# First two chunks of a mixing layer back to back, and a new order in attention's last step

**Profiler page.** The page is one execution under the profiler, slowest core; times in us unless marked ns, Lnnn a source line. Parts: engine busy times, 40 slices in busy tenths (PEclk is TensorE's granted clock), DMA queues, the critical chain, the costliest instruction groups (busy, mean ns, idle before and its releaser), DMA issues. The chain is left out here.

```text
span 1598.6 us, 46975 instructions
## 1 busy us (share of the span) xinstructions
PE 1497.0 (94%) x16866; PEld 1144.6 (72%) x16866; DVE 1403.0 (88%) x3860; ACT 1323.6 (83%) x2442; POOL 1134.8 (71%) x909
## 2 busy tenths in 40 slices
PE   5999978899999999999999999999999999889998
PEld 4888745577777677766767776766677777678887
DVE  6999669999999999999999999999999999857885
ACT  5999668888888888888888888888888878759996
POOL 4665367778787887877787878787887777623443
PEclk8999999999999999999999999999999999989999
DMA  5242248899999999999999999999999998962331
GB/s 214 93 126 93 90 80 140 166 173 174 181 176 175 170 172 174 182 172 179 171 173 172 168 180 178 177 173 179 168 168 169 177 162 159 174 162 85 107 107 67
DMA packets 729886, 247.94 MB, mean 155 GB/s; under 512 B 689588, under 2 KB 716472, under 8 KB 729656
## 3 DMA queue, kind: packets, MB, share of 16 engines
q1 hardware_dynamic: 711816, 228.93, 75.6%
q10 hardware_dynamic: 17840, 16.00, 3.7%
HBM read 47.73 MB, written 25.17 MB: 46 GB/s over the span
## 5 line engine op out<-in xcount | busy, mean ns | idle before, releaser
L1502 ACT ACTIVATE at_prob<-at_prob,at_top 128x256 f32<-128x256 f32 (+1 forms) x1024 | 428.3, 491 | 20.0 <-DVE at_top L1338 17.7
L1338 DVE CUSTOM_DVE_ANT_0 at_prob<-banks,at_masks,pre_s_scale 128x256 f32<-128x256 f32 (+1 forms) x1024 | 421.0, 471 | 26.5 <-PE banks L1778 10.1
L1350 DVE TENSOR_TENSOR at_halves<-at_prob,at_halves 128x1024 f16<-128x1024 f32 (+1 forms) x256 | 333.1, 1301 | 4.4 <-ACT at_halves L1511 4.3
L1663 PE MATMUL banks<-at_xt,pre_w_h 128*128 128x512 f16 x1024 | 298.2, 384 | 7.5 <-ACT at_v_l L1530 4.7
L1778 PE MATMUL banks<-at_kt,at_qt 32*128 32x256 f32 (+1 forms) x4096 | 252.4, 382 | 45.1 <-POOL at_qt L1240 20.5
L1778 PEld LDWEIGHTS banks<-at_kt,at_qt 32*128 32x128 f32 x4096 | 197.7, 186 | 106.7 <-issue 102.1
L1511 ACT ACTIVATE at_halves<-at_prob 128x1024 f16<-128x1024 f32 (+1 forms) x256 | 263.4, 1029 | 6.1
L1734 PE MATMUL banks<-at_v_h,at_pt 128*128 128x65 f16 x1984 | 208.7, 195 | 11.6 <-DMA at_pt<-at_halves 7.6
L1220 POOL TENSOR_TENSOR at_q_by<-at_q_first,at_tables 128x512 f32<-128x512 f32 x128 | 174.6, 1368 | 63.0 <-DVE at_halves L1350 61.0
L1230 POOL TENSOR_TENSOR at_kt<-at_k_by 128x512 f32<-128x512 f32 x128 | 171.7, 1341 | 64.6 <-DVE at_halves L1350 61.8
L1734 PEld LDWEIGHTS banks<-at_v_h,at_pt 128*128 128x128 f16 x1984 | 182.4, 98 | 46.3 <-issue 25.2
(11 more groups left out here) (124 smaller groups left out, 3311.8 us busy)
## 6 DMA issues: line engine op xcount, KB each, us to landing
f_x<-in_x SPq DMA_DIRECT2D x16, 512.0 KB, 3.6
x_after_ffn<-f_x SPq DMA_DIRECT2D x16, 512.0 KB, 2.6
f_x<-x_after_attention SPq DMA_DIRECT2D x16, 512.0 KB, 4.5
out_x<-f_x SPq DMA_DIRECT2D x16, 512.0 KB, 3.0
at_x_res<-x_after_ffn ACTq DMA_DIRECT2D x61, 128.0 KB, 2.8
x_after_attention<-at_x_res ACTq DMA_DIRECT2D x58, 128.0 KB, 1.9
at_x_ln<-x_after_ffn SPq DMA_DIRECT2D x32, 128.0 KB, 3.0
at_tables<-in_cos SPq DMA_DIRECT2D x16, 256.0 KB, 3.6
```

Source lines behind the costliest of these rows:

```text
L1338: last = nc.vector.tensor_tensor_reduce(out=prob[:, n % 2, h, low:2 * P], in0=s_ps[:, h, n % 2 * 2 * P + low:(n % 2 + 1) * 2 * P], in1=mas ...
L1350: nc.vector.tensor_tensor(parts[:, 1, :, :], prob[:, n % 2, :, keys_from(t, b):2 * P], parts[:, 0, :, :], ALU.subtract).then_inc(p_low, 1)
L1502: last = nc.scalar.activation(at, at, ACT.Exp, bias=top[:, n % 2, h:h + 1], scale=-1.0)
L1663: last = nc.tensor.matmul(pr_ps[:, half, :].rearrange("p (b t) -> p b t", b=SB), w[wp][:, k, at:at + P], xt[:, r, :, xp, k, :], start=n == ...
```

**Old kernel.**

- median of 3 runs: 1597.86 us (1597.71 to 1599.3)
- profiled execution: 1600.48 us, span 1598.6 us
- TensorE busy: 1497.0 us (94% of the span)
- VectorE busy: 1403.0 us (88%)
- ScalarE busy: 1323.6 us (83%)
- GpSimd busy: 1134.8 us (71%)

**Task.**

```python
x = x + attn_a(layernorm(x))        # every token of a batch gets one row: (W @ ln(x)[:, 1] + b)
x = x + ffn(layernorm(x))
x = x + attn_b(layernorm(x))        # 16 heads of 64, banded over 128-blocks
x = x + ffn(layernorm(x))

def ffn(x, W_r, W_k, W_v, mu_r, mu_k):
    x_prev = shift_by_one_token(x)
    xr = mu_r * x + (1.0 - mu_r) * x_prev
    xk = mu_k * x + (1.0 - mu_k) * x_prev
    r = sigmoid(xr @ W_r.T)
    k_act = square(relu(xk @ W_k.T))
    return r * (k_act @ W_v.T)
```

**Change tried.** In the head, VectorE rather than GpSimd adds the broadcast row to chunk 1, and takes chunk 1's moments before the low part of the weights and the three other broadcast rows. ScalarE normalizes chunk 1 before it rounds chunk 0's high parts, and makes chunk 1's shifted copies before chunk 0's relu. TensorE transposes chunk 1 before the keys of chunk 0, and VectorE mixes chunk 1 before the moments of chunk 3. In attention's last step the output product moves ahead of two value products, the next layer's moments move behind the maxima, its shift behind a context, and the low part of its keys ahead of the last context and of the mixing for receptance; ScalarE rounds the last context before receptance's high part.

```diff
         def take(c, h):
-            if real(c) and c > 0:
+            if real(c) and c > 1:
...
-        def first_take():
-            dve.wait_ge(moved[0], loads(0))
+        def first_take(c):
+            dve.wait_ge(moved[c], loads(c))
...
         def step(c):
             if value is not None and c == -2:
+                first_take(1)
                 shift_of(0)
+                moments(1)
                 weights_low()
                 for b in range(1, BATCH):
                     value_of(b)
-                moments(1)
             elif value is not None and c == -1:
+                shift_of(1)
                 mixed(0, R, 0)
                 mixed(0, K, 1)
                 mixed(0, K, 0)
                 mixed(0, R, 1)
-                shift_of(1)
                 low_of(0, K)
                 low_of(0, R)
                 moments(2)
+            elif value is not None and c == 0:
+                mixed(1, R, 0)
+                mixed(1, K, 1)
+                mixed(1, K, 0)
+                mixed(1, R, 1)
+                shift_of(2)
+                moments(3)
...
         def opening(residual):
-            low_of(0, K)
             low_of(0, R)
...
     def scalar(act_e):
...
                 square_of(c, 1)
                 square_of(c, 0)
-                if c == -1:
-                    high_of(0, K)
-                    high_of(0, R)
                 normalize(c + 2, 0)
                 normalize(c + 2, 1)
-                if c != -1:
-                    high_of(c + 1, K)
-                    high_of(c + 1, R)
+                high_of(c + 1, K)
+                high_of(c + 1, R)
...
-                relu_of(c + 1, 1)
-                behind_of(c + 2, R, 0)
-                relu_of(c + 1, 0)
+                if c == -1:
+                    behind_of(1, R, 0)
+                    relu_of(0, 1)
+                    relu_of(0, 0)
+                else:
+                    relu_of(c + 1, 1)
+                    behind_of(c + 2, R, 0)
+                    relu_of(c + 1, 0)
...
             high_of(0, K)
+            context_high()
             high_of(0, R)
-            context_high()
...
     def tensor(pe):
...
             values(c - 1, 0)
-            if value is not None and c == 0:
-                keys_of(0, 1)
-                keys_of(0, 0)
-                transposes(1, 1)
-                transposes(1, 0)
-                receptance(0, 0)
-                receptance(0, 1)
-            elif value is not None:
+            if value is not None:
                 transposes(c + 1, 1)
                 transposes(c + 1, 0)
                 values(c - 1, 1)
...
-        def last_step(next_moments, next_shift, next_keys_mixed, next_receptance_mixed):
+        def last_step(next_moments, next_shift, next_keys_mixed, next_keys_low, next_receptance_mixed):
             t = STEPS - 1
-            next_moments(0)
             tops(t, 0)
             tops(t, 1)
             context(t - 1, 1)
...
             tops(t, 3)
             context(t - 1, 3)
+            next_moments(0)
             p_low_of(t, 2)
+            context(t, 0)
             next_shift(0)
-            context(t, 0)
             p_low_of(t, 3)
             context(t, 1)
             residual(t - 5)
             next_keys_mixed()
             context(t, 2)
+            next_keys_low()
+            context(t, 3)
             next_receptance_mixed()
-            context(t, 3)
...
             scores(t, 1)
             values_product(t - 1, 2)
+            output(t - 5)
             values_product(t - 1, 3)
             values_product(t, 0)
-            output(t - 5)
             values_product(t, 1)
             next_transposes()
             output(t - 4)
```

More of the change, by code:

```diff
@@ L324, in take @@
         def take(c, h):
-            if real(c) and c > 0:
+            if real(c) and c > 1:
                 pool.wait_ge(moved[c % SLOTS], loads(c))
                 pool.wait_ge(vb_made, c // CPB + 1)
-                if c == 1:
-                    pool.wait_ge(valued, done(0, 1, 2))
+                if c == 2:
+                    pool.wait_ge(valued, done(1, 1, 2))
                 row = vb[:, c // CPB, :].unsqueeze(1).broadcast_to([P, 2, C])
@@ L362, in value_of @@
                                     ALU.add).then_inc(vb_made, 1)
-        def first_take():
-            dve.wait_ge(moved[0], loads(0))
+        def first_take(c):
+            dve.wait_ge(moved[c], loads(c))
             dve.wait_ge(vb_made, 1)
-            nc.vector.tensor_tensor(x[:, 0, :, :], x[:, 0, :, :], vb[:, 0, :].unsqueeze(1).broadcast_to([P, CB, C]),
+            nc.vector.tensor_tensor(x[:, c, :, :], x[:, c, :, :], vb[:, 0, :].unsqueeze(1).broadcast_to([P, CB, C]),
                                     ALU.add).then_inc(valued, 2)
@@ L372, in vector @@
             value_of(0)
-            first_take()
+            first_take(0)
         if weights is not None:
@@ L454, in step @@
                 moments(2)
+            elif value is not None and c == 0:
[5 more added lines that the diff above has]
+                moments(3)
             elif value is not None:
-                if c > 0:
-                    low_of(c, K)
+                low_of(c, K)
                 shift_of(c + 2)
-                if c > 0:
-                    low_of(c, R)
+                low_of(c, R)
                 gate_value(c - 1, 0)
@@ L484, in first_mixed, with first_keys_mixed, first_receptance_mixed, first_keys_low @@
                 mixed(0, m, k)
+        def first_keys_mixed():
+            first_mixed(K)
+        def first_receptance_mixed():
+            first_mixed(R)
+        def first_keys_low():
+            low_of(0, K)
         def opening(residual):
-            low_of(0, K)
             low_of(0, R)
@@ L497, in opening @@
             shift_of(2)
-        return step, moments, shift_of, lambda: first_mixed(K), lambda: first_mixed(R), opening
+        return step, moments, shift_of, first_keys_mixed, first_keys_low, first_receptance_mixed, opening
     def scalar(act_e):
@@ L1903, in _ @@
         def _(dve):
-            f1, _, _, _, _, _ = ffn1.vector(dve)
+            f1, _, _, _, _, _, _ = ffn1.vector(dve)
             (first_moments, first_shift, first_low, wide_bias, output_bias, at, last_step,
              residual) = attn.vector(dve)
-            f2, moments, shift_of, keys_mixed, receptance_mixed, f2_opening = ffn2.vector(dve)
+            f2, moments, shift_of, keys_mixed, keys_low, receptance_mixed, f2_opening = ffn2.vector(dve)
             for c in range(-4, 14):
@@ L1922, in _ @@
                 at(t)
-            last_step(moments, shift_of, keys_mixed, receptance_mixed)
+            last_step(moments, shift_of, keys_mixed, keys_low, receptance_mixed)
             f2_opening(residual)
```

**Predicted.** TensorE was taken to bound the kernel over its length, waiting at head and seam for chains of small steps; 1597.9 - 3.5 (head) - 3.5 (seam: 4.0 less 0.5) = 1590.9 us, range 1587.0 to 1596.0.

**After the run.** New time over old: 0.9979, so close to no change.

The changed kernel takes 1595.13 us (median of 14 runs, 1593.10 to 1597.28) against 1598.80 us (14 runs, 1596.83 to 1599.72). The ratio is 0.9979 with a 95% interval of 0.9971 to 0.9987: faster by 0.21%, about 3.4 us by that ratio (the two medians are 3.7 us apart). The forecast was 7 us.

The account below looks back on a forecast made before the run.

Parts of the forecast that it names:

- TensorE waits for chains of small steps at both places: Head and seam: TensorE, bounding the kernel over its length, waits there for chains of small steps on VectorE, ScalarE and GpSimd.
- Head: chunk 0's chain 1 to 2 us earlier, its keys at 23.5 us: Head: with VectorE taking chunk 1's addition, chunk 0's chain runs 1 to 2 us earlier, keys at about 23.5, from 25.21.
- Head: chunk 1 follows without a wait for mixing, 3.5 us: Head: chunk 1's mixing at about 26 to 27, its keys at about 35 instead of 39.06; 3.5 us counted.
- Seam: moving the moments gives 1.8 us: Seam: maxima no longer wait for the next layer's moments; about 1.8 us of the scores' 4.44 us wait comes back.
- Seam: the output product fills a wait, 1 us: Seam: the output product, moved, fills TensorE's wait behind a value product, about 1 us.
- Seam: the keys no longer wait, with the rest 4.0 us: Seam: keys, after a 2.02 us wait, no longer wait for last context and receptance's mixing; 4.0 us in all.
- Less 0.5 us for the last context's transfer: Seam: 0.5 us off the 4.0, since output products behind the keys still wait for the last context's transfer.
- The way to the other side: the transposes of chunk 1 ahead of chunk 0's keys lose both gains: Head and seam: transposes' wait, lower clock and delayed low halves lose both gains, 1599.5 us; within 0.2% 0.14, slower 0.04.

**Why the prediction was too large.**

The change made the kernel 0.21% faster, 3.4 us, where 7 us were forecast, 3.5 at the head and 3.5 at the seam. With the head's new order alone the kernel took 1.9 us less, with the seam's alone 1.1 us less: most of the shortfall is the seam's. There the forecast added up three waits that would go, but other waits took their place. And a second chain, which the forecast took for a deduction of 0.5 us, lets the end move little: attention's last context, its rounding, its low part and its transposing transfer. In what follows, eight profiles are those of the kernel before, the changed kernel and six others, each with a part of the change left out or one step of it moved; the seam stretch is the time from the last step's first scores to the second mixing layer's chunk 1 keys.

*TensorE waits for chains of small steps at both places.* Right. At the head TensorE waited 6.11 us for the low half of chunk 0's mixing before, and at the seam 4.44 us for the maxima.

*Head: chunk 0's chain 1 to 2 us earlier, its keys at 23.5 us.* Wrong. They start at 25.82, 25.21 before; 0.4 of these 0.6 us is a load that landed later in this profile (2.55 us, 2.17 before). The forecast freed GpSimd from chunk 1's addition and gave that addition to VectorE, but did not ask whether the two engines hold each other up. VectorE's addition (11.91 to 13.10 us) covered GpSimd's small add of chunk 0, which took 1.09 us instead of 0.20. With that addition behind chunk 0's shift the small add took 0.20 and the shift 0.16 instead of 1.22, and chunk 0's normalization started at 13.31 us instead of 15.61, and against 15.00 before: the 1 to 2 us were there to be had. The Trainium skill, "SBUF — State Buffer", section "Who interferes with whom", says that a VectorE instruction with two SBUF inputs contends with a GpSimd instruction that reads SBUF; the trace agrees, 1.09 us against 0.20 for the same small add.

*Head: chunk 1 follows without a wait for mixing, 3.5 us.* The mechanism was right, the size too high. Chunk 1's mixing came at 28.54 us, not 26 to 27, since chunk 0's chain had not moved, but its keys no longer waited behind it: they start at 36.1 to 36.9 us in five profiles with the new head, mean 36.5, against 39.06 and 39.86 in two with the old one, 2.9 us earlier. Attention's first projection product is 2.8 us earlier by the same profiles (196.2 against 199.05). With the new head alone the kernel took 0.9988 (0.9980 to 0.9997) of the time before, 1.9 us less; with scatter of that size the runs don't tell 1.9 from 2.9.

*Seam: moving the moments gives 1.8 us.* Right for the wait, wrong for the end. The last step's second scores come 1.74 us earlier (5.54 us after its first scores, 7.28 before), the same 5.54 in all six profiles with the new order there. But the moments now stand ahead of a low half and a context that the value products need, and the normalized chunk that the transposes need is only 0.8 us earlier (21.3 us after the first scores, 22.1 before). TensorE's waits for contexts grew from 1.9 to 5.1 us, and a 2.0 us wait for the normalized chunk is new.

*Seam: the output product fills a wait, 1 us.* Wrong. With the product in its old place and all else changed, the seam stretch took 51.9 us, no more than in three profiles with it moved (52.2 to 54.0, mean 53.4), and the kernel 0.9973 of the time before against 0.9979, which the intervals don't separate. In the changed kernel TensorE stood idle for 2.02 us in front of the transposes, 0.44 with the product in its old place; behind the longer wait the granted clock was 0.72, and the transposes took 1.94 us against 1.07 before.

*Seam: the keys no longer wait, with the rest 4.0 us.* This sum is the step that failed. With 1.8 for the moments and 1 for the output product it leaves about 1.2 us for the keys, and it takes each removed wait as time won at the end. The keys do start 2.5 us earlier (30.1 against 32.5 us after the first scores), but receptance's low half then isn't ready: TensorE waits 1.91 us for it, and receptance runs at a granted clock of 0.67, 4.13 us against 3.05 before. The keys themselves ran at full clock, 3.05 us of work against 4.44 at 0.62, but of the 2.5 us only 0.9 were left at the end of receptance. With the keys' low half put back in its old place the kernel took the same 0.9979 of the time, and the seam stretch was 53.5 against 53.4 us. So this part is worth nothing measurable.

*Less 0.5 us for the last context's transfer.* Mis-sized: this is a limit on the whole sum. TensorE's output product behind receptance reads what that transfer brings, and in the kernel before it already started with the landing, 40.0 us after the first scores. So the seam could gain no more than the landing moved, 1.5 us in the changed kernel (to 38.5), where 3.5 were forecast; the work behind it is 14.35 to 14.7 us in eight profiles. In the changed kernel TensorE came 0.6 us later still, since receptance ended late: there its own waits and clock, and not the transfer, were the last to end. The product started within 0.1 us of the landing in five profiles and at most 1.0 behind in the other three. In two kernels that reached the end of receptance sooner, at a full clock (the output product in its old place; a value product moved ahead of an output product), TensorE stood 1.71 and 1.82 us for the transfer. The last context itself came 0.9 us earlier with the new order (means 29.9 against 30.8 us), and the seam stretch is 0.9 us shorter (53.4 against 54.3), with 1.8 us between profiles of one seam; timed alone, the new seam gave 0.9993 (0.9984 to 1.0001), 1.1 us, which excludes 3.5 and not 0. Moving the last transfer alone wasn't tried, so that an earlier landing would shorten the seam is argued, not shown. Nor is it known why the transfer took 4.3 us to land with the old seam and up to 6.0 with the new one.

The two halves alone add up to 1.9 + 1.1 = 3.0 us, and 3.4 were measured together.

*The way to the other side: the transposes of chunk 1 ahead of chunk 0's keys lose both gains.* TensorE did wait 4.51 us in front of these transposes, but they did not hold chunk 0's keys up. The keys start 1.28 us after VectorE starts their low half, in the changed kernel (24.54 and 25.82) as in the one before (23.93 and 25.21) and 1.27 to 1.29 us in all eight profiles, so the low half still sets them.

**What to carry to other kernels.**

When several waits at a seam are shortened, follow every chain that meets at the next long stretch and price the one that becomes last, here a context's rounding, low part and transfer: 8.6 to 9.6 us from the context to the product that reads it, in eight profiles; the sum of the waits removed is only an upper bound. Work moved from GpSimd to VectorE can hold up the very GpSimd step that it was to free, so look at what GpSimd runs in that moment. For changes of a few us, compare points inside the profiles (first keys of a chunk, a stretch between two products) over several kernels that share the code, not two spans.

**What the runs showed that I had not expected.**

- A small GpSimd add of 128x4 took 0.20 us alone and 1.09 beside VectorE's 128x1024 addition. VectorE's 128x4 shift took 1.22 us where GpSimd's next addition had just started, and 0.16 where it had not.
- Work that starts earlier out of an idle time may run at the lower clock. With VectorE's addition behind chunk 0's shift, chunk 0's keys began 1.7 us earlier, at a granted clock of 0.50 (1.2 GHz) until about 28 us, and only 0.4 us was left at chunk 1's keys.
- The last context's transfer took 4.3 to 6.0 us from issue to landing in eight profiles. Where a value product moved ahead brought the context 1.2 us earlier, the transfer took 6.0 us instead of 4.6 and landed 0.3 us later.
- Attention's steps ahead of the last, of the same code in all eight kernels, took 1186.9 to 1189.1 us from profile to profile, a scatter of 2.2 us, twice the seam's gain.
